# Expert tiles of layer two in pairs, two pairs between steps, on one core

**Trace summary.** One profiled execution on the slowest core, in us unless ns is written; L12 is line 12 of the kernel. 1 busy time (PEld: TensorE's weight loads), 2 busy tenths in 40 slices (PEclk: granted clock), 3 DMA queues, 4 the chain that ended last, 5 costly groups with the idle time before them and its releaser, 6 DMA issues.

```text
span 553.6 us, 8123 instructions
## 1 busy us (share of the span) xinstructions
PE 389.9 (70%) x2228; PEld 309.5 (56%) x2228; DVE 304.7 (55%) x807; ACT 199.9 (36%) x501; POOL 285.6 (52%) x283
## 2 busy tenths in 40 slices
PE   2584898378697887889586775943977888777600
PEld 0462455176376555778585662832866787766600
DVE  4968477023463486452989961500555666655364
ACT  1471242033133226552230001121655666656361
POOL 2736057742655377501098775763355555564443
PEclk9997799678799699798699695885989799899955
DMA  9999936303321211100001132413122222221094
GB/s 251 395 180 174 200 97 162 106 24 96 81 68 36 62 39 38 40 1 0 1 7 48 53 106 57 124 39 83 47 72 75 68 67 64 73 82 50 11 313 142
DMA packets 63305, 50.27 MB, mean 91 GB/s; under 512 B 7314, under 2 KB 58200, under 8 KB 63006
## 3 DMA queue, kind: packets, MB, share of 16 engines
q1 hardware_dynamic: 56704, 36.92, 28.0%
q0 software_dynamic: 6400, 12.50, 6.9%
q10 hardware_dynamic: 158, 0.33, 0.3%
HBM read 26.18 MB, written 24.22 MB: 91 GB/s over the span
## 4 chain that ended last, share of the span: by engine, by line
PE 26%; DVE 13%; issue 8%; POOL 3%; ACT 3%; DMA 2%; another core or an unknown queue 2%; ACTq 1%; DVEq 0%; SPq 0%; POOLq 0%
PE psS L1070 13%; PE psO L1070 11%; POOL slots L753 3%; DVE ys L1701 1%; DMA work<-moe 1%; PE psT L1339 1%; DVE xres L1773 1%; ACTq L1022 1%; DVE hT L1701 1%; DVE late L1701 1%; ACT row L951 1%; DVE work L1706 1%; PE psS L1320 1%; PE psT L1174 0%
## 5 line engine op out<-in xcount | busy, mean ns | idle before, releaser
L753 POOL DMA_INDIRECT slots<-row,slot x96 | 109.7, 1142 | 82.7 <-issue 49.1
L762 POOL DMA_INDIRECT moe<-ys,xs x64 | 63.6, 994 | 71.5 <-DVE ys L1751 35.9
L1070 PE MATMUL psS<-xsT,w12r 128*128 128x128 f32 x288 | 51.2, 304 | 12.2 <-ACT xsT L1032 11.5
L1070 PE MATMUL psO<-w12r,hT 128*128 128x128 f32 x288 | 50.2, 301 | 10.7 <-issue 7.4
L1025 ACT ACTIVATE w12r<-w 128x514 f32 x72 | 45.6, 634 | 33.3 <-PE psO L1070 23.0
L1070 PE MATMUL psS<-work 128*128 128x512 f32 (+3 forms) x96 | 43.6, 571 | 17.4 <-DVE work L1550 8.8
L1070 PEld LDWEIGHTS psS<-xsT,w12r 128*128 128x128 f32 x288 | 41.2, 207 | 17.7 <-ACT xsT L1032 14.8
L1070 PEld LDWEIGHTS psO<-w12r,hT 128*128 128x128 f32 x288 | 41.5, 208 | 14.4 <-issue 13.6
L1070 PE MATMUL psO<-work 128*128 128x128 f32 x288 | 43.1, 296 | 7.8 <-issue 7.8
L1070 PEld LDWEIGHTS psO<-work 128*128 128x128 f32 x288 | 39.3, 210 | 8.2 <-issue 8.1
L1751 DVE TENSOR_TENSOR ys<-psO,b 128x128 f32<-128x128 f32 x72 | 20.9, 290 | 41.4 <-PE psO L1070 28.9
(11 more groups left out here) (285 smaller groups left out, 851.4 us busy)
## 6 DMA issues: line engine op xcount, KB each, us to landing
slots<-xs SPq DMA_DIRECT2D x13, 516.0 KB, 13.2
xs<-slots SPq DMA_DIRECT2D x64, 64.5 KB
work<-moe SPq DMA_DIRECT2D x8, 512.0 KB, 3.9
xres<-in_x SPq DMA_DIRECT2D x4, 512.0 KB, 9.8
mats<-in_fw SPq DMA_DIRECT2D x1, 2048.0 KB, 11.4
moe<-xs SPq DMA_DIRECT2D x4, 512.0 KB, 7.5
mats<-in_iv SPq DMA_DIRECT2D x8, 256.0 KB, 2.8
xT<-moe SPq DMA_DIRECT2D x4, 512.0 KB, 8.5
```

What stands on the lines that cost most here:

```text
L753: pool.indirect_dma_start(dst[:, :], bass.IndirectOffsetOnAxis(ap=slots[:, i:i + 1], axis=0), row[:, i, :], None, bounds_check=bound, oob_ ...
L762: pool.indirect_dma_start(dst[:, :], bass.IndirectOffsetOnAxis(ap=row_slots[l][m][:, D:ROWW].bitcast(I32), axis=0), ys[:, n % UNROLL, :], ...
L1070: return pe.matmul(o, lhsT, rhs, start=start, stop=stop)
```

**Starting point.**

| | us |
|---|---|
| median of 3 runs | 558.27 (551.03 to 559.22) |
| profiled execution | 555.7 |
| its span | 553.6 |
| TensorE busy in the span | 389.9 (70%) |
| VectorE busy | 304.7 (55%) |
| GpSimd busy | 285.6 (52%) |
| ScalarE busy | 199.9 (36%) |

**Task.**

```python
topk_p, topk_i = jax.lax.top_k(softmax(xm @ Wg), 2)
...
for e in range(8):
    h = jax.nn.relu(xs @ W1[e] + b1[e])      # 128 -> 256
    ye = h @ W2[e] + b2[e]                   # 256 -> 128
    y = y + (e_sorted == e)[:, None] * ye
y = y * p_sorted[:, None]
out = zeros.at[tok_idx].add(y)
```

**Modification.** The tiles of layer two's expert loop go in pairs. Step p on TensorE handles the rows of pair p+4, the hidden layer of pair p+2 and the output of pair p. Transposed rows and hidden layers get three buffers each, each for a pair, and the weights a ring of four pairs; a pair's tiles still have weights of their own. The second bias joins the weights that ScalarE copies, so VectorE evicts a pair with one instruction. The ring of 12 row buffers is kept. To make room, constants that were repeated along a row are stored once and broadcast, and some tables share space. The weights of an expert come in one transfer, and SyncE's loop over row loads is unrolled.

```diff
-    for name, n in (... ("rank", E * NT), ("e_cap", E * NT),
+    for name, n in (... ("rank", E), ("e_cap", E),
-                    ... ("tile_no", TILES1 * E),
+                    ... ("tile_no", TILES1),
-W_RING = 3
-W_COLS = H1 + 2 + 2 * D
+W_RING = 8
+RING_PAIRS = W_RING // 2
+W_COLS = H1 + 2 + 3 * D
+PAIRS1 = TILES1 // 2
 RING = (16, 12)
...
-        xsT = sb("xsT", [P, 2, P])
-        hT = sb("hT", [P, 2, 2, P])
+        xsT = sb("xsT", [P, 3, 2 * P])
+        tables = sb("tables", [P, 6, E, NT])
+        hT = tables[:, :, :, :].rearrange("p n e i -> p (n e i)").rearrange("p (n f q) -> p n f q", n=3, q=P)
...
# SyncE
+            def load_rows(l, src, n):
+                m = n % RING[l]
+                if n >= RING[l]:
+                    wait_sent_back(sp, l, n - RING[l])
+                sp.dma_start(row_slots[l][m], src[n * P:(n + 1) * P, :]).then_inc(xs_loaded[m], 16)
-            expert_rows(1, slots1, TILES1)
+            for n in range(RING[1]):
+                load_rows(1, slots1, n)
+            for n in range(TILES1):
+                if n + RING[1] < TILES1:
+                    load_rows(1, slots1, n + RING[1])
# GpSimd
-                pool.wait_ge(e_ys[l], n + 1 if l else n // GROUP + 1)
+                pool.wait_ge(e_ys[l], n // 2 + 1 if l else n // GROUP + 1)
# ScalarE
-            for n in range(-2, TILES1):
+            for p in range(-4, PAIRS1):
+                if 0 <= p + 3 < PAIRS1:
+                    copy_weights(2 * p + 6)
+                    copy_weights(2 * p + 7)
+                if p + 4 < PAIRS1:
+                    take_rows(p + 4)
+                if 0 <= p + 2 < PAIRS1 and p % 2 == 0:
+                    hidden(p + 2)
...
# TensorE
-            def expert_rows(n):
-                pe.wait_ge(xs_loaded[n % RING[1]], turn(1, n))
-                if n >= 2:
-                    pe.wait_ge(e_xT[1], n - 1)
-                pe.transpose(TP[n % 2][:, 0:P], row_slots[1][n % RING[1]][:, 0:D], ident).then_inc(e_t[1], 1)
+            def expert_rows(p):
+                if p >= 2:
+                    pe.wait_ge(e_xT[1], p - 1)
+                for t in range(2):
+                    n = 2 * p + t
+                    pe.wait_ge(xs_loaded[n % RING[1]], turn(1, n))
+                    last = pe.transpose(TP[p % 2][:, t * P:(t + 1) * P], row_slots[1][n % RING[1]][:, 0:D], ident)
+                last.then_inc(e_t[1], 1)
...
-            for n in range(-2, TILES1):
-                if n + 2 < TILES1:
-                    expert_rows(n + 2)
-                if 0 <= n + 1 < TILES1:
-                    expert_hidden(n + 1)
-                if 0 <= n:
-                    expert_out(n)
-                for kind, k in conv_pe_at(n):
+            for p in range(-4, PAIRS1):
+                if p + 4 < PAIRS1:
+                    expert_rows(p + 4)
+                if 0 <= p + 2 < PAIRS1:
+                    expert_hidden(p + 2)
+                if 0 <= p:
+                    expert_out(p)
+                for kind, k in conv_pe_at(2 * p) + conv_pe_at(2 * p + 1):
                     {"inv": inverse, "yt": transpose_y, "wo": project_y}[kind](k)
# VectorE
-            def expert1_out(n):
-                m = n % UNROLL
-                e = dve.value_load(expert[0:1, n:n + 1], min_val=0, max_val=E - 1)
-                if n >= UNROLL:
-                    wait_sent_back(dve, 1, n - UNROLL)
-                dve.wait_ge(e_y[1], n + 1)
-                tt(ys[:, m, :], O[n % 2][:, 0:D], b2[:, bass.ds(e, 1), :].rearrange("p e d -> p (e d)"),
-                   ALU.add).then_inc(e_ys[1], 1)
+            def expert1_out(p):
+                m = 2 * p % UNROLL
+                for n in (2 * p, 2 * p + 1):
+                    if n >= UNROLL:
+                        wait_sent_back(dve, 1, n - UNROLL)
+                dve.wait_ge(e_y[1], p + 1)
+                tt(ys[:, m:m + 2, :], O[p % 2][:, 0:2 * D].rearrange("p (t d) -> p t d", d=D),
+                   pair_w[p % RING_PAIRS][:, :, B2_AT:W_COLS], ALU.add).then_inc(e_ys[1], 1)
+            for p in range(-1, PAIRS1):
+                if p + 2 < PAIRS1 and p % 2:
+                    expert1_hidden(p + 2)
+                if p >= 0:
+                    expert1_out(p)
+                for n in (2 * p, 2 * p + 1):
+                    for _ in range(conv_dve_at(n)):
+                        next(back)
```

More of the change, by code:

```diff
@@ L60, in _const_columns @@
     at = 0
-    for name, n in (("ident", P), ("before", P), ("mask", P), ("rank", E * NT), ("e_cap", E * NT),
-                    ("carry", E * NT), ("decay", J), ("minus_half", J), ("tile_no", TILES1 * E),
+    for name, n in (("ident", P), ("before", P), ("mask", P), ("rank", E), ("e_cap", E),
+                    ("carry", E * NT), ("decay", J), ("minus_half", J), ("tile_no", TILES1),
                     ("token", NT), ("token2", NT), ("token2b", NT)):
@@ L133, in constants @@
     e = np.arange(E)
-    put("rank", np.repeat(E - e, NT))
-    put("e_cap", np.repeat(e * CAP, NT))
+    put("rank", E - e)
+    put("e_cap", e * CAP)
     put("carry", np.tile(np.arange(NT) > 0, E))
@@ L139, in constants @@
     put("minus_half", -0.5)
-    put("tile_no", np.repeat(np.arange(TILES1), E))
+    put("tile_no", np.arange(TILES1))
     token = np.arange(T).reshape(NT, P).T
@@ L152 @@
 N_FILL = (TILES0 + TILES1 + NT) // 8
-N_L1W = 2 + E + 4
+N_L1W = E + 4
 FILT_RADIX_AT, FILT_DFT_AT = 3, 6
@@ L165 @@
 ADD_AT = 21
-W_RING = 3
-W_COLS = H1 + 2 + 2 * D
+W_RING = 8
+RING_PAIRS = W_RING // 2
+W_COLS = H1 + 2 + 3 * D
+B1_AT, W2_AT, B2_AT = H1, H1 + 2, H1 + 2 + 2 * D
+PAIRS1 = TILES1 // 2
 RING = (16, 12)
@@ L225, in two_layer_kernel @@
                      fsmall_in, wv_in, wu_in, wg1_in, bvuo_in, wo_in,
-                      w1_in, b1_in, w2_in, b2_in, out):
+                      w12_in, out):
     ctx = ExitStack()
@@ L253, in two_layer_kernel @@
         w0 = sb("w0", [P, E, D])
-        b2 = sb("b2", [P, E, D])
         bias = sb("bias", [P, NBIAS])
@@ L258, in two_layer_kernel @@
         w12 = sb("w12", [P, E, W_COLS])
+        ring = sb("ring", [P, 6 * W_COLS])
         wv = sb("wv", [P, D])
@@ L265, in two_layer_kernel @@
         hspec0 = sb("hspec0", [P, 2, 2, D])
-        stats = sb("stats", [P, NT, 6])
+        pair_w = [a.rearrange("p (n h) -> p n h", h=W_COLS) for a in (
+            ring[:, 0:2 * W_COLS], ring[:, 2 * W_COLS:4 * W_COLS], ring[:, 4 * W_COLS:6 * W_COLS],
+            hspec[:, :, :, :].rearrange("p c a d -> p (c a d)")[:, 0:2 * W_COLS])]
         mv = sb("mv", [P, NT, 2])
@@ L272, in two_layer_kernel @@
         ys = sb("ys", [P, UNROLL, D])
-        xsT = sb("xsT", [P, 2, P])
-        hT = sb("hT", [P, 2, 2, P])
-        w12r = sb("w12r", [P, W_RING, W_COLS])
+        xsT = sb("xsT", [P, 3, 2 * P])
+        stats = xsT[:, :, :].rearrange("p n q -> p (n q)")[:, 0:NT * 6].rearrange("p (i s) -> p i s", s=6)
+        tables = sb("tables", [P, 6, E, NT])
+        rel, score, expl, oh1, oh2, cum = (tables[:, n, :, :] for n in range(6))
+        hT = tables[:, :, :, :].rearrange("p n e i -> p (n e i)").rearrange("p (n f q) -> p n f q", n=3, q=P)
         late = sb("late", [P, TILES1 * E])
         ecmp = late[0:1, :].rearrange("p (n e) -> p n e", e=E)
-        xsT0 = [hT[:, :, :, :].rearrange("p n f q -> p (n f q)"), late[:, 0:GROUP * P]]
+        xsT0 = [hT[:, 0, :, :].rearrange("p f q -> p (f q)"), late[:, 0:GROUP * P]]
         lg = sb("lg", [P, E, NT])
[L281 to L285, removed]
         ohb = sb("ohb", [P, E, NT], BF16)
-        cum = sb("cum", [P, E, NT])
         m1 = sb("m1", [P, NT])
@@ L305, in two_layer_kernel @@
         expert = sb("expert", [1, TILES1], I32)
-        WORK = 17200
+        WORK = 17128
         work = sb("work", [P, WORK])
@@ L331, in two_layer_kernel @@
         hx, ht, hg, pe_sb = (w12[:, :, :].rearrange("p e h -> p (e h)")[:, n * L:(n + 1) * L] for n in range(4))
-        fw_small = w12r[:, :, :].rearrange("p n h -> p (n h)")[:, 0:2 * FO + D + 2]
+        fw_small = ring[:, 0:2 * FO + D + 2]
         filt_v, filt_spec = ys, hspec
@@ L355, in two_layer_kernel @@
         uv = part(4 * W, "p (s a w) -> p s a w", s=2, w=W)
-        w12r_rows = w12r[:, :, :].rearrange("p n h -> p (n h)")[:, 0:8 * ROWW].rearrange("p (n w) -> p n w", w=ROWW)
+        ring_rows = ring[:, 0:8 * ROWW].rearrange("p (n w) -> p n w", w=ROWW)
         w0_rows = w0[:, :, :].rearrange("p e d -> p (e d)")[:, 0:4 * ROWW].rearrange("p (n w) -> p n w", w=ROWW)
         row_slots = [[xs[:, m, :] for m in range(UNROLL)] + [a[:, m, :] for m in range(RING[l] - UNROLL)]
-                     for l, a in enumerate((w12r_rows, w0_rows))]
+                     for l, a in enumerate((ring_rows, w0_rows))]
         S = [ps(f"psS{n}", [P, 2, 512]) for n in range(2)]
@@ L381, in over_e, with over_i @@
             return a[:, :].unsqueeze(1).to_broadcast([P, E, NT])
+        def over_i(name):
+            return col(name).unsqueeze(2).to_broadcast([P, E, NT])
         ident = col("ident")
```

(116 more changed lines are left out.)

**Effect.** The kernel now needs 7.9% more time.

The changed kernel took 601.97 us (median; 596.52 to 608.48), the kernel before 557.76 us beside it: a ratio of 1.079, 95% interval 1.073 to 1.085. The profiled execution took 597.83 us with a span of 596.0 us, against a span of 553.6 us before, so 42.4 us are to be found. The comparisons are among undisturbed executions.

The account below looks back on a forecast made before the run. The prediction took layer two's expert loop as bound by 12 row slots: round trip 6.9 plus TensorE 2.2 is 9.1 us per two steps, 4.55 a pair; thirty pairs add 19 us, smaller constants save about 1: 577 us, range 561 to 598.

Parts of the forecast that it names:

- the direction: Whole kernel: slower by over 2%, chance 0.65; within 2%, 0.2; faster by over 2%, 0.15.
- round trip of 6.9 us: Layer two's expert loop: eviction 0.6, to GpSimd 0.76, one send 1.27, landing 2.14, load and semaphores 2.1 us.
- the TensorE term of the sum: Layer two's expert loop: a pair's TensorE work, twice 0.11 + 0.45 + 0.45 us, and some waits, 2.2 us.
- the loop's unbound ends: Pairs at the expert loop's ends, not held by row slots: a few us quicker, about offset by a slower clock.
- the forecast of +19 us: Layer two's expert loop: 30 x (4.55 - 3.91) us a pair, added by waiting for row slots.
- thirty pairs: Pairs of layer two's expert loop taken as bound by the row ring, at 4.55 us each instead of 3.91.
- the smaller constants: Start of the kernel: 0.5 MB less to load, about 1 us gained.
- the tile's chain: Layer two's expert loop before: each tile's way through TensorE, ScalarE, VectorE and back ends last; 1.96 us a tile.
- The prediction's rival: Expert loop: round trip hidden, sends set pace, some 35 us less, about 524 us; faster by over 2%, chance 0.15.

**Why the kernel became slower, and where the prediction was right and wrong.**

The main cause: step p on TensorE starts with the rows of pair p+4, and the ring kept 12 row buffers. The five pairs p to p+4 hold ten of them, so only one pair's worth is left for the round trip, and the rows wait for pair p-2 to be evicted, sent back, landed and its buffers loaded again. The chain took 10.7 us for two pairs. Two edits, each alone, gave the time back with all the pairing kept: 16 row buffers instead of 12 took 552.1 us (14 took 557.9), and rows asked for three pairs ahead instead of four, with the 12 buffers, 552.2 us. The change had taken 602.0 us; the kernel before took 558.6 us beside the two edits. TensorE's waits for row loads fell from 51.2 to 7.1 us with 16 buffers.

**Right: the direction and the mechanism.** The prediction named this chain: rows of pair p+4 waiting for the whole round trip of pair p-2. Its round trip of 6.9 us, put together from the eviction, the semaphore to GpSimd, one send, the landing and the load, was 6.8 us in the changed kernel. On the landing the Trainium skill, page "DMA: Bandwidth & Descriptors", section "Anatomy of one DMA — SWDGE (gpsimd) path", gives a fit of about 2.0 us plus bytes over 436e3 a us, an estimate of 2.15 us for the 65.5 KB of a send; the trace agrees, 2.14 us before and 2.27 after.

**Wrong: the TensorE term of the sum.** This is the step that failed. The prediction added the pair's TensorE work to the round trip at 2.2 us, read from rows of the kernel before, and took a slower clock as something that the loop's unbound ends would cancel. It measured 3.9 us in a turn of 10.7 us, 0.48 + 1.71 + 1.72, since the engine stood idle between the row loads and the granted clock fell to 0.61 in some stretches. So the chain is self-made in part: waiting lowers the clock, and the lower clock lengthens the chain that is waited for. With 8 products that nobody reads added to each step without convolution work, in the time in which TensorE waits, the granted clock stayed at 1.00 from 420 us on, the kernel took 593.8 us and a turn of the chain 8.93 us, 4.47 us a pair, where the prediction had 4.55. The Trainium skill, page "TensorE: Matmul & The Clock Gate", section "Part 1: The HAM clock gate", says that the low clock is the default and that activity releases it; the rows agree, 0.61 in stretches with idle gaps, 1.00 with the gaps filled.

**Wrong: what the forecast of +19 us left out.** The forecast missed by 25 us (577 against 602). In the profiled executions the stretch from the first send back to the last grew by 42.3 us (135.2 to 177.5) where the prediction added 19, so 23 more. Of these, 10.5 us went when the 8 added products kept the clock up, net of what those products cost themselves. Of the other 13, about 7 are in the counting: the prediction raised thirty pairs from 3.91 to 4.55 us, but its 3.91 had the fill in it. The sends before were 3.81 us a pair apart, and all 35.5 intervals at 4.55 would have been 26 us more. The last 5.5 us are turns above the forecast: with the clock up a pair took 4.70 us on average instead of 4.55, and some sends landed after 3.5 to 4.3 us instead of 2.3. Why these were late was not tried.

The fill, two more pairs of lead before the first output, was not in the sum either: from the first transposition to the first send it went from 5.5 to 12.0 us. Against these stand 4.2 us at the end that the prediction did not have, and 2.2 us at the start, where it had about 1 for the smaller constants. The 2.2 us can't be put down to the change: in the changed kernel and three of the edited ones the loop's first transposition came anywhere from 380.8 to 388.2 us, in the kernel before at 383.0.

**Wrong too: the rival's price for hiding the tile's chain.** The prediction's rival put the loop at the sends' pace of 1.27 us a tile if row loads came in time, about 524 us. With 16 buffers they did, but for 7.1 us of waits, and the kernel took 552.1 us, 0.7% below the kernel before (interval 0.2 to 1.2%). A pair took 3.62 us instead of 3.81, 6.7 us less in all, and the longer fill took back 6.2 of it. The span was 4.8 us shorter, and 4.1 us of that went after the start of the last send. What sets the 3.62 us was not tried: ScalarE's weight copies wait 18.4 us for evictions there, and TensorE 10.7 us for the copies, which is no proof.

**What to carry to other kernels.**

Before you lengthen the lead of a stage, count the buffers of every ring that it reads: those held by the lead are taken from the round trip, and the pace is the round trip plus the consumer's own work, divided by the steps that are left. Price the consumer's work at the clock it will have when it waits, not at the one it had when it was busy. A shorter lead can be as good as more buffers: here 12 buffers with three pairs ahead equalled 16 with four.

**What the runs showed of the hardware.**

The clock in the loop followed the filling of idle time: 0.61 to 0.91 in the stretches from 420 to 555 us of the changed kernel, 1.00 from 420 us on with 8 products added to each step without a piece of the convolution, and 1.00 from 420 to 540 us with 16. A pair's output, 8 passes, took 1.72 us in the stretch at 0.61 and 0.89 us in the one at 1.00. Sixteen added products of 128x128 in 32-bit floats, one behind the other, took 3.57 us at full clock, 0.22 us each; the trace shows each as two passes. The changed kernel also ended about 4 us sooner after the last send had landed (23.5 us, from 572.48 to 596.0, where it was 27.8, from 525.84 to 553.6), and so did the kernels of the experiments (25.6 to 25.8 us from the start of the last send, where it was 29.9); nothing in the runs tells which part of the change does that.
